# Attention scores from two fp32r parts in partition halves instead of three bf16 parts over 115 rows

## The chip, the cores and the metric

One Trainium2 chip, eight cores, one program that runs on all of them. The metric is the device time in microseconds of the slowest core. "DVE" is VectorE, "ACT" is ScalarE, "POOL" is GpSimd, "PE" is TensorE with "PEld" for its weight loads, "SP" is SyncE, which issues nearly all DMAs.

## The reference

A pre-norm transformer block on x of shape (2, 1024, 512) in float32: x + attention(layernorm(x)), then x + FFN(layernorm(x)).

```
q = rope(h @ Wq.T)  # 32 heads of 16;   k = rope(h @ Wk.T), v = h @ Wv.T  # 8 heads of 16
logits = q @ k.T / 4, causal;  attn = softmax(logits);  x = x + (attn @ v) @ Wo.T
x = x + (silu(h @ Wg.T) * (h @ Wu.T)) @ Wd.T   # inner width 1376
```

Wq and Wk are scaled so that scores are large; a score from plain bf16 operands would be too coarse, hence operands in parts.

## The kernel before

**Split.** Four cores share one sequence. Each computes keys and values for all 1024 tokens, and 256 queries of its own (32 of each block of 128). Four query heads share a key head, so for each of the 8 key heads n a core has 1024 query columns (`COLS`), in 8 groups g of 128 (4 heads x 32 tokens).

**Parts.** fp32r is a 4-byte type that TensorE multiplies in one pass with shortened precision. The projections use an upper and a lower fp32r part of each operand (three matmuls each). The scores use bf16: rotated queries and keys are split in three bf16 parts (ScalarE rounds, `part` L670; DVE subtracts, `rest` L948; POOL or DVE takes the last part, `last_part` L521 and L931). Key and query parts are stacked in 112 partition rows (`STACK`: key parts 0, 1, 2 against query part 0, again against query part 1, key part 0 against query part 2, 16 rows each), so one matmul gives the whole score.

**How stacks are made.** SP stores the parts in DRAM (`store_k` L378, `store_q` L395) and loads them again in stacked form (`load_k` L384: head 1, then heads 2 to 7 in three DMAs; `load_q` L401). DVE copies each query stack from `q_rows` into `q_stack` in group order (`stack_queries` L967). Head 0 doesn't wait for that: TensorE stacks it by matmuls with selection matrices (`first_keys` L1162, `first_queries` L1173) that POOL builds early (`set_picks` L588), and ScalarE copies the result (L682 to L692).

**Maxima and exponentials.** For a head, 8 maximum units g = 7 to 0 (`max_scores` L1219) give scores with the queries in partitions, 128(g+1) keys wide, in banks 0 to 3; DVE adds the mask and takes the row maximum (`max_unit` L955, line L964). POOL splits the 128x8 negated maxima in three bf16 parts by five small operations (`split_neg_max` L534). TensorE transposes them (`turn` L1247), ScalarE copies the 24x128 result (`neg_rows` L727) and issues a DMA that puts them as three rows under the query stack (rows 112 to 114, against rows of ones in `k_stack`). So the exponential matmuls (`exp_scores` L1254, keys in partitions, 115 rows) give score minus maximum at once; on diagonal blocks a matmul of 128 columns (L1267) adds the causal mask. ScalarE takes the exponential (L724) out of a ring of three banks (4 to 6), and `times_values` (L1271, line L1287, for the last head L1293) multiplies by the values in strips of 32 output columns, one strip for each query head.

**The order of the work.** It is written by hand. A head has 11 exponential units e = 0 to 10 of 512, 512, 512, 384, 512, 256, 512, 128, 512, 384 and 256+128 columns. `MAX_AFTER` (L113) puts maximum units behind them: after units 0 to 2 those of head n+1 with g = 3 to 0, after units 3, 4, 6, 8 those of head n+2 with g = 7 to 4. The turn of head n+1 follows unit 6. Values follow units 0, 1, 5, 7, 8, 9, 10. Each engine takes its instructions in program order, so a wait holds all that is behind it.

```
MAX_AFTER = {0: [(1, 3)], 1: [(1, 2), (1, 1)], 2: [(1, 0)], 3: [(2, 7)], 4: [(2, 6)], 6: [(2, 5)], 8: [(2, 4)]}
for n in range(NKV):
    for e in range(NU):
        exp_scores(n, e)
        for ahead, g in MAX_AFTER.get(e, []):
            if n + ahead < NKV:
                max_scores(n + ahead, g)
```

**Around it.** The rope steps r run over `ROPES` (L61): key chunk 0, query chunk 0, key chunk 1, query chunks 1, 2, 3. The last two are `LATE`: ScalarE moves them out of PSUM, DVE shuffles them and POOL multiplies and adds (`late_rotation` L498), before in the stretches of heads 0 and 1. While heads 2 to 7 run, SP loads the output weights and the first FFN weights, paced by the DMAs of the negated maxima (L459); ScalarE, POOL and DVE split them in parts. After the last head comes the output projection (L1305), the second layernorm, and the FFN (L1394, L1406), bound by TensorE.

Of the kernel before, what the change touches and what calls it, by code (L numbers as in the profile page):

```python
# [11 lines left out]

# [7 lines left out]
ALU = mybir.AluOpType  # L20
# [5 lines left out]
P = 128  # L26
# [15 lines left out]
PARTS = 3  # L42
TERMS = [PARTS, PARTS, 1]
STACK = sum(TERMS) * HD
STACKM = STACK + PARTS
SLOTS = 4
# [5 lines left out]
PAIR_OF_ONES = float(np.array([0x3F803F80], np.uint32).view(np.float32)[0])  # L52
# [12 lines left out]
SOON = (2, 3)  # L65
LATE = (4, 5)

# [20 lines left out]
def part2_count(r, by_dve):  # L88

    return sum((u in SOON) == by_dve for u in range(r + 1))  # L90

# [6 lines left out]
def ring_order():  # L98

    order = []  # L100
    for n in range(NKV):
        for e in range(NU):
            order.append(("exp", n, e))
            if e == TURN_AFTER and n + 1 < NKV:
                order.append(("turn", n + 1, 0))
    return order
# [31 lines left out]
def build(nc, x_keys, x_own, wqkv_t, wo_t, wgu_t, wd_t, cos_t, sin_t, masks, v_rows, out):  # L138

    with ExitStack() as ctx:  # L140
# [12 lines left out]
        k_first_ps = [ps[0:STACK, s, :] for s in (2, 3)]  # L153
        q_first_ps = [ps[0:STACK, s, :] for s in (0, 1)]
        neg_first_ps = [ps[0:STACKM, s, :] for s in (6, 7)]
# [25 lines left out]
        neg_max = sb("neg_max", [P, PARTS, ST], BF16)  # L181
        neg_max_t = sb("neg_max_t", [PARTS * ST, P], BF16)
# [17 lines left out]
        with ExitStack() as until_b:  # L200
# [1275 lines left out]
```

## Time and profile before

| | |
|---|---|
| median of three runs | 198.05 us (197.3 to 201.27) |
| the profiled execution, span of its slowest core (core 3) | 198.4 us |
| spans of the eight cores in it | 193.3 to 198.4 us |
| PE busy | 166.3 us, 84% |
| DVE busy | 121.4 us, 61% |
| ACT busy | 103.7 us, 52% |
| POOL busy | 86.2 us, 43% |

The span runs from the first to the last instruction of a core; the profile gives no other time of that execution. Stages on core 3: projections and rope until some 38 us, attention until some 137 us, the end of the projection and the layernorm until 147 us, the FFN to the end. A busy share is a mean over all of these; what a change in one stage is worth is read there.

### The profile page before, as it was taken

What the parts mean: (1) busy time and instruction counts of PE and PEld (TensorE: products, weight loads), DVE (VectorE), ACT (ScalarE), POOL (GpSimd) and SP (SyncE); (2) the same over time, 40 slices, a digit from 0 to 9 for tenths busy, and PEclk for the clock granted to TensorE, in tenths of its full rate; (3) what the DMA queues carried; (4) which work ended last, traced back from release to release, by engine and by line L of the source; (5) the groups of instructions that cost most, each with busy time, mean ns of one, the idle gap of its engine ahead of it and who ended that gap; (6) DMA issues with size and microseconds to landing.
All of it is one profiled execution on the core that took longest, in us unless ns stands there. A gap on an engine that the chain in (4) does not pass through costs nothing.

```text
span 198.4 us, 3847 instructions; the slowest of 8 cores (193.3 to 198.4 us)
## 1 busy us (share of the span) xinstructions
PE 166.3 (84%) x1388; PEld 111.7 (56%) x1388; DVE 121.4 (61%) x279; ACT 103.7 (52%) x219; POOL 86.2 (43%) x130
## 2 busy tenths in 40 slices
PE   5379986899407998959999996989679999999993
PEld 4267765586102443314344342555379999999992
DVE  2389698696714494965769956934843555664222
ACT  3389536815401687735597776665574444343121
POOL 8892579302060263462054627645000555666300
PEclk9999999999955999985999999999979999999998
DMA  5998000574880013449092950484200451000002
GB/s 126 280 288 285 2 5 0 191 147 113 158 141 1 1 43 94 116 128 297 21 241 85 241 184 3 143 229 132 85 3 0 106 134 41 0 0 2 3 0 106
DMA packets 21728, 20.71 MB, mean 104 GB/s; under 512 B 2461, under 2 KB 16285, under 8 KB 21709
## 3 DMA queue, kind: packets, MB, share of 16 engines
q1 hardware_dynamic: 21520, 20.42, 37.7%
q8 instruction: 11, 0.18, 0.4%
q10 hardware_dynamic: 189, 0.04, 0.1%
q14 instruction: 8, 0.07, 0.1%
HBM read 18.32 MB, written 2.10 MB: 103 GB/s over the span
## 4 chain that ended last, share of the span: by engine, by line
PE 55%; DMA 16%; DVE 8%; POOL 6%; issue 6%; SPq 5%; ACT 3%; ACTq 0%; POOLq 0%
PE banks L1394 17%; PE banks L1264 8%; PE banks L1406 8%; PE banks L1287 7%; PE banks L1237 7%; DMA k_stack<-k_rows_dram 6%; DMA q_stack<-neg_max_t 4%; DMA x_in<-in_x_keys 3%; DMA q_rows_dram<-q_parts 3%; PE banks L1305 2%; SPq L407 2%; DVE stats L865 2%; PE banks L1267 1%; SPq L398 1%; PE banks L1293 1%
## 5 line engine op out<-in xcount | busy, mean ns | idle before, releaser
L964 DVE CUSTOM_DVE_ANT_0 masked<-banks,mask 128x1024 bf16<-128x1024 f32 (+3 forms) x64 | 46.3, 752 | 21.6 <-PE banks L1237 21.3
L724 ACT ACTIVATE probs<-banks 128x512 f32<-128x512 f32 (+3 forms) x88 | 42.8, 524 | 31.7 <-PE banks L1267 26.3
L1264 PE MATMUL banks<-q_stack,k_stack 115*128 115x512 bf16 (+1 forms) x96 | 32.1, 350 | 4.5 <-DMA q_stack<-neg_max_t 3.0
L1237 PE MATMUL banks<-k_stack,q_stack 112*128 112x512 bf16 (+1 forms) x96 | 27.2, 354 | 10.3 <-DMA k_stack<-k_rows_dram 8.2
L1394 PE MATMUL banks<-xn_hi,up_hi 128*128 128x256 f32 (+1 forms) x88 | 25.5, 290 | 0.1
L1394 PE MATMUL banks<-xn_lo,up_hi 128*128 128x256 f32 (+1 forms) x88 | 25.4, 288 | 0.0
L1394 PE MATMUL banks<-xn_hi,up_lo 128*128 128x256 f32 (+1 forms) x88 | 25.3, 288 | 0.0
L1287 PE MATMUL banks<-probs,v_all 128*32 128x256 f32 (+7 forms) x448 | 24.7, 305 | 0.0
L584 POOL CAST wd_hi<-wd_raw 128x512 fp32r<-128x512 f32 (+1 forms) x8 | 9.7, 1211 | 29.6 <-PE banks L1406 29.6
L1264 PEld LDWEIGHTS banks<-q_stack,k_stack 115*128 115x128 bf16 x96 | 9.5, 99 | 22.1 <-ACT probs L724 9.5
L1237 PEld LDWEIGHTS banks<-k_stack,q_stack 112*128 112x128 bf16 x96 | 8.6, 104 | 19.5 <-DMA k_stack<-k_rows_dram 8.5
L1394 PEld LDWEIGHTS banks<-xn_hi,up_hi 128*128 128x128 f32 (+1 forms) x88 | 17.2, 195 | 0.9 <-issue 0.5
L1045 DVE TENSOR_TENSOR up_lo<-up_raw,up_hi 128x1024 fp32r<-128x1024 f32 (+1 forms) x11 | 14.2, 1295 | 5.3 <-ACT up_hi L756 5.2
L1394 PEld LDWEIGHTS banks<-xn_lo,up_hi 128*128 128x128 f32 (+1 forms) x88 | 17.2, 195 | 0.4
L1394 PEld LDWEIGHTS banks<-xn_hi,up_lo 128*128 128x128 f32 (+1 forms) x88 | 17.2, 195 | 0.0
L586 POOL TENSOR_TENSOR wd_lo<-wd_raw,wd_hi 128x512 fp32r<-128x512 f32 (+1 forms) x11 | 14.5, 1325 | 5.7 <-ACT wd_hi L765 5.1
L1115 DVE TENSOR_TENSOR prod<-banks,gate 128x256 f32<-128x256 f32 (+1 forms) x11 | 4.7, 424 | 19.0 <-PE banks L1394 10.2
L1287 PEld LDWEIGHTS banks<-probs,v_all 128*32 128x32 f32 x448 | 8.7, 111 | 10.8 <-issue 5.8
L1267 PE MATMUL banks<-hidden,ident 128*128 128x128 bf16 x64 | 13.7, 227 | 0.0
L756 ACT ACTIVATE up_hi<-up_raw 128x1024 fp32r<-128x1024 f32 (+1 forms) x8 | 8.3, 1038 | 8.9 <-PE banks L1394 8.9
L844 ACT ACTIVATE gate<-banks 128x256 f32<-128x256 f32 (+1 forms) x11 | 4.2, 384 | 15.5 <-PE banks L1394 15.5
L531 POOL TENSOR_TENSOR w_lo<-w_raw,w_hi 128x512 fp32r<-128x512 f32 x6 | 8.6, 1440 | 7.4 <-ACT w_hi L652 7.4
(158 smaller groups left out, 340.6 us busy)
## 6 DMA issues: line engine op xcount, KB each, us to landing
up_raw<-in_wgu_t SPq DMA_DIRECT2D x10, 512.0 KB, 6.2
wd_raw<-in_wd_t SPq DMA_DIRECT2D x10, 256.0 KB, 3.0
x_in<-in_x_keys SPq DMA_DIRECT2D x8, 256.0 KB, 6.9
q_rows<-q_rows_dram SPq DMA_DIRECT2D x8, 192.0 KB, 3.7
k_stack<-k_rows_dram SPq DMA_DIRECT2D x2, 576.0 KB, 9.4
w_raw<-in_wqkv_t SPq DMA_DIRECT2D x1, 1024.0 KB, 10.8
wo_raw<-in_wo_t SPq DMA_DIRECT2D x4, 256.0 KB, 3.8
k_rows_dram<-k_parts SPq DMA_DIRECT2D x2, 384.0 KB, 3.2
```

The costliest lines, as they stand in the source:

```text
L531: pool.tensor_tensor(w_lo[:, :, cols], w_raw[:, :, cols], w_hi[:, :, cols].bitcast(F32), ALU.subtract).then_inc(w_lo_done, 1)
L584: pool.tensor_copy(wd_hi[0:r, s, :], raw).then_inc(wd_hi_done, 1)
L586: pool.tensor_tensor(wd_lo[0:r, s, :], raw, wd_hi[0:r, s, :].bitcast(F32), ALU.subtract).then_inc(wd_lo_done, 1)
L724: act.activation(probs[:, (NS * n + j) % PRING, at:at + cols], ring_ps[i % ERING][:, 0:cols], ACT.Exp, scale=SCALE).then_inc(ring_read, 1)
L964: dve.tensor_tensor_reduce(masked[:, i % MRING, 0:w], max_ps[:, b0:b0 + w], mask[:, SEQ - w:], 1.0, NEG, ALU.add, ALU.max, maxima[:, n % 2 ...
L1045: dve.tensor_tensor(up_lo[:, s, :, :, 0:r].rearrange("p w k c -> p (w k) c"), up_raw[:, i % URAW, :, :, 0:r].rearrange("p w k c -> p (w k) ...
L1237: mm = pe.matmul(max_ps[:, b0 + k0:b0 + k1], q_stack[s][0:STACK, g * GCOLS:(g + 1) * GCOLS], k_stack[0:STACK, n, k0:k1], start=True, stop= ...
L1264: mm = pe.matmul(ring_ps[i % ERING][:, at:at + cols], k_stack[0:STACKM, n, t * P:(t + 1) * P], q_stack[s][0:STACKM, q0:q0 + cols], start=T ...
L1267: mm = pe.matmul(ring_ps[i % ERING][:, at:at + GCOLS], ident16[:, :], hidden[:, :], start=False, stop=True)
L1287: mm = pe.matmul(o_ps[rows, GR * t:].rearrange("p (g r) -> p g r", r=GR), v, head, start=(t == 0), stop=(t == ST - 1), skip_group_check=True)
L1394: mm = pe.matmul(bank[0:r, :], b[:, s, w, k, 0:r], x[:, k, :], start=(k == 0 and p == 0), stop=(k == KT - 1 and p == 2))
L1406: mm = pe.matmul(y_ps[a], h[0:r, i % 2, a * P:(a + 1) * P], w[0:r, s, :], start=False, stop=(i == IT - 1 and p == 2), skip_group_check=True)
```

## The change

Scores come from two fp32r parts (upper and lower) and three terms: key upper, lower, upper against query upper, upper, lower, 16 rows each. With the three rows of the negated maxima, which now lie first, a head has 51 rows. The stacks of heads 0, 1, 4, 5 lie in partitions 0 to 50, those of 2, 3, 6, 7 in 64 to 114. Keys go from `k_parts` straight into `k_stack`, three DMAs of 16 rows for a head (two times three for heads 0 and 1); queries still go through DRAM, in 4-byte elements. Head 0 is stacked like the others; the selection matrices and their matmuls and copies go. Query stacks are copied by DVE for heads 0 and 1, before the first maxima, and by POOL for the others. The negated maxima of a head are turned by eight matmuls of 128 columns in two banks, and ScalarE copies them into the stack in two copies, without a DMA. The mask of a diagonal block is added by a matmul over 64 rows of the head's half. Each maximum unit is now a generator, run behind its exponential unit's matmuls as before. The late rotations stand before the first maxima on POOL.

```diff
-PARTS = 3
-TERMS = [PARTS, PARTS, 1]
+PARTS = 2
+TERMS = 3
+KEY_PART = (0, 1, 0)
+QUERY_PART = (0, 0, 1)
+NEG_PARTS = 3
+ROWS = NEG_PARTS + TERMS * HD
+HALF = 64
...
+def half_of(n):
+    return HALF * ((n // 2) % 2)
+
+def slot_of(n):
+    return n // 4 * 2 + n % 2
...
-        q_stack = [sb(f"q_stack{s}", [P, COLS], BF16) for s in range(SLOTS)]
-        q_rows = [sb(f"q_rows{s}", [STACK, 2, GH, OWN], BF16) for s in range(2)]
-        k_stack = sb("k_stack", [P, NKV, SEQ], BF16)
+        q_stack = sb("q_stack", [P, 2, COLS], F32R)
+        q_rows = sb("q_rows", [P, 2, GH, OWN])
+        k_stack = sb("k_stack", [P, PAIRS, SEQ], F32R)
...
+        def stack_queries(engine, n):
+            rows = slice(half_of(n), half_of(n) + ROWS)
+            engine.wait_ge(q_in[n // 2], 16 * TERMS)
+            if n >= 4:
+                engine.wait_ge(ring_filled, RING_AT["exp", n - 4, NU - 1] + 1)
+            engine.tensor_copy(q_stack[rows, n % 2, :].rearrange("p (g h r) -> p h g r", h=GH, r=GR),
+                               q_rows[rows, n % 2, :, :].rearrange("p h (g r) -> p h g r", r=GR)
+                               ).then_inc(stack_done[n in DVE_STACKS], 1)
...
+            def stack_keys(n, cols):
+                row, slot, rows = half_of(n) + NEG_PARTS, slot_of(n), slice(HD * n, HD * (n + 1))
+                for term, part in enumerate(KEY_PART):
+                    sp.dma_start(k_stack[row + term * HD:row + (term + 1) * HD, slot, cols].bitcast(F32),
+                                 k_parts[rows, part, cols].bitcast(F32)).then_inc(k_in[n], 16)
+            def store_queries(c):
+                wait_lo(sp, ROPE_AT["q", c])
+                for part in range(PARTS):
+                    sp.dma_start(q_dram[c, part, :, :], q_parts[part][:, c, :].bitcast(F32)).then_inc(q_stored[c], 16)
+            def gather_queries(c):
+                row = half_of(2 * c) + NEG_PARTS
+                sp.wait_ge(q_stored[c], 16 * PARTS)
+                if c >= 2:
+                    wait_stack(sp, 2 * (c - 2) + 1)
+                for term, part in enumerate(QUERY_PART):
+                    to = q_rows[row + term * HD:row + (term + 1) * HD, :, :, :]
+                    sp.dma_start(to.rearrange("d i h t -> d (i h) t"),
+                                 q_dram[c, part, :, :].rearrange("(r d) t -> d r t", d=HD)).then_inc(q_in[c], 16)
...
+            stack_keys(0, slice(0, CHUNK))
+            store_queries(0)
+            stack_keys(1, slice(0, CHUNK))
+            gather_queries(0)
+            wait_lo(sp, ROPE_AT["k", 1])
+            stack_keys(0, slice(CHUNK, SEQ))
+            stack_keys(1, slice(CHUNK, SEQ))
+            store_queries(1)
+            stack_keys(2, slice(0, SEQ))
+            gather_queries(1)
+            stack_keys(3, slice(0, SEQ))
+            for c in range(2, QC):
+                store_queries(c)
+                for n in range(2 * c, 2 * c + 2):
+                    stack_keys(n, slice(0, SEQ))
+                gather_queries(c)
...
                 if n + 1 < NKV:
-                    sp.wait_ge(neg_in[(n + 1) % SLOTS], neg_count(n + 1))
+                    sp.wait_ge(ring_read, RING_AT["turn", n + 1, 1] + 1)
...
+            pool.memset(q_rows[:, :, :, :], 0.0).then_inc(const_set, 1)
...
-            set_picks()
...
+            for r in LATE:
+                late_rotation(r)
+            pool.wait_ge(lo_done[1], len(LATE))
+            stack_queries(pool, 2)
+            wait_stack(pool, 2)
             split_neg_max(0)
             for n in range(NKV):
                 if n + 1 < NKV:
                     split_neg_max(n + 1)
+                if n + 3 < NKV:
+                    pool.wait_ge(neg_split, 5 * (n + 2))
+                    stack_queries(pool, n + 3)
+                    wait_stack(pool, n + 3)
...
-            def neg_rows(n):
+            def neg_rows(n, b):
+                half, i = half_of(n), RING_AT["turn", n, b]
                 act.wait_ge(ring_filled, i + 1)
-                act.activation(neg_max_t[:, :], ring_ps[i % ERING][0:PARTS * ST, 0:P // 2].bitcast(BF16), ACT.Copy
-                               ).then_inc(ring_read, 1)
-                act.wait_ge(ring_read, i + 1)
-                act.dma_start(q_stack[s][STACK:STACKM, :].rearrange("m (g c) -> m g c", c=GCOLS), neg_max_t[:, :]
-                              ).then_inc(neg_in[s], 16)
+                act.activation(q_stack[half:half + NEG_PARTS, n % 2, b * CHUNK:(b + 1) * CHUNK],
+                               ring_ps[i % ERING][0:NEG_PARTS, :], ACT.Copy).then_inc(ring_read, 1)
...
-            rest(0)
-            rest(1)
+            lower(0)
+            lower(1)
...
+            for r in LATE:
+                rotate(r)
             dve.wait_ge(mask_set, 1)
-            dve.wait_ge(const_set, 3)
+            dve.wait_ge(const_set, 4)
+            stack_queries(dve, 0)
+            stack_queries(dve, 1)
...
-                    mm = pe.matmul(max_ps[:, b0 + k0:b0 + k1], q_stack[s][0:STACK, g * GCOLS:(g + 1) * GCOLS],
-                                   k_stack[0:STACK, n, k0:k1], start=True, stop=True)
-                mm.then_inc(scores_max, 1)
+                    mm = pe.matmul(max_ps[:, b0 + k0:b0 + k1], q_stack[half:half + ROWS, n % 2, g * GCOLS:(g + 1) * GCOLS],
+                                   k_stack[half:half + ROWS, slot, k0:k1], start=True, stop=True)
+                    if k1 == w:
+                        mm.then_inc(scores_max, 1)
+                    yield
...
-            def turn(n):
+            def turn(n, b):
...
+                for g in range(ST // 2):
+                    mm = pe.matmul(ring_ps[i % ERING][0:NEG_PARTS, g * P:(g + 1) * P], neg_max[:, :, b * ST // 2 + g], ident16[:, :],
+                                   start=True, stop=True)
+                mm.then_inc(ring_filled, 1)
...
                     if diagonal:
-                        mm = pe.matmul(ring_ps[i % ERING][:, at:at + GCOLS], ident16[:, :], hidden[:, :], start=False, stop=True)
+                        mm = pe.matmul(ring_ps[i % ERING][:, at:at + GCOLS], mask[half:half + HALF, SEQ - P:],
+                                       hidden[half:half + HALF, :], start=False, stop=True)
...
+                for _ in beside:
+                    pass
...
-            first_keys(0)
-            first_queries()
-            first_keys(1)
+            queries(2)
+            for k in range(KT):
+                values_by_rows(1, k)
+            queries(3)
+            for c in range(HALVES):
+                turn_values(c)
+            for g in range(ST - 1, -1, -1):
+                for _ in max_scores(0, g):
+                    pass
+            for g in range(ST - 1, ST // 2 - 1, -1):
+                for _ in max_scores(1, g):
+                    pass
+            for b in range(2):
+                turn(0, b)
```

## Rows read from the trace of the kernel before

**Rows 1.** Spans of the cores: the slowest of the eight.

```profile
core 3: 198.4 us, clock 0.946
```

**Rows 2.** The chain that ended last: start, duration in us, what held it.

```profile
36.75 2.24 DMA q_rows_dram<-q_parts
...
49.25 11.60 DMA k_stack<-k_rows_dram
...
73.95 3.39 DMA q_stack<-neg_max_t
...
83.17 5.12 DMA q_stack<-neg_max_t
...
155.44 2.87 PE banks L1394 x24
```

**Rows 3.** Windows of core 3, cut at the output copies.

```profile
core 3: us, PE busy (x) PEld busy (x) DVE busy (x) ACT busy (x) POOL busy (x), PEclk, DMA share, GB/s
52.70:60.90 8.20, 0.03 (x2) 0.02 (x2) 2.07 (x9) 0.81 (x2) 3.18 (x8) 0.58 0.75 126
61.70:70.40 8.70, 8.70 (x93) 3.47 (x92) 5.62 (x12) 5.09 (x12) 1.49 (x2) 0.86 0.01 3
70.40:79.40 9.00, 8.36 (x98) 3.66 (x97) 5.73 (x18) 6.75 (x16) 4.53 (x10) 1.00 0.28 74
79.40:91.60 12.20, 9.79 (x98) 3.91 (x97) 9.39 (x24) 6.56 (x15) 5.71 (x11) 0.86 0.52 155
91.60:101.60 10.00, 10.00 (x98) 4.12 (x99) 6.17 (x16) 6.80 (x16) 2.37 (x6) 0.83 0.51 130
101.60:118.80 17.20, 16.79 (x195) 7.23 (x194) 14.47 (x38) 13.13 (x31) 8.06 (x17) 1.00 0.67 193
118.80:128.80 10.00, 8.35 (x96) 3.93 (x95) 8.19 (x15) 6.66 (x16) 6.80 (x10) 1.00 0.22 71
```

**Rows 4.** Timeline of TensorE: first and fifth exponential unit of head 0.

```profile
50.26 0.38 PE L1264 MATMUL banks<-q_stack,k_stack 115*128 115x512 bf16 x1
...
61.71 0.63 PE L1264 MATMUL banks<-q_stack,k_stack 115*128 115x512 bf16 x1
```

**Rows 5.** DVE: timeline of two subtractions; the query stack copies; the maxima.

```profile
29.14 0.41 DVE L953 TENSOR_TENSOR x_in<-x_in,q_parts 128x256 f32<-128x256 f32 x1
...
33.96 0.86 DVE L953 TENSOR_TENSOR x_in<-x_in,k_parts 128x512 f32<-128x512 f32 x1 [0.70 <-ACT k_parts L675]
...
L973 DVE COPY q_stack<-q_rows x7: 421/427/1232, 45.7 to 108.4; 112x1024 bf16<-112x1024 bf16 x7
...
L964 DVE CUSTOM_DVE_ANT_0 masked<-banks,mask 128x1024 bf16<-128x1024 f32 (+3 forms) x64 | 46.3, 752 | 21.6 <-PE banks L1237 21.3
```

**Rows 6.** DMA issues: time of issue on SyncE, and median time to landing.

```profile
L392 SPq DMA_DIRECT2D k_stack<-k_rows_dram x6: 329/420/455, 41.0 to 49.2; - x6
...
39.01 1.84 SPq L407 DMA_DIRECT2D q_rows<-q_rows_dram  x3
...
q_rows<-q_rows_dram SPq DMA_DIRECT2D x8, 192.0 KB, 3.7
```

**Rows 7.** POOL: a copy to fp32r, ns min/median/max.

```profile
L568 POOL CAST attn_hi<-attn x3: 396/398/741, 88.3 to 128.7; 128x256 fp32r<-128x256 f32 x3
```

**Rows 8.** Timeline of TensorE around values; weight loads of the FFN (mean ns).

```profile
112.13 0.64 PE L1287 MATMUL banks<-probs,v_all 128*32 128x256 f32 x8
112.70 0.39 PE L1264 MATMUL banks<-q_stack,k_stack 115*128 115x512 bf16 x1
112.92 0.22 PE L1267 MATMUL banks<-hidden,ident 128*128 128x128 bf16 x1
...
133.44 0.50 PE L1305 MATMUL banks<-wo_hi,attn_hi 128*128 128x512 f32 x1
133.78 0.39 PE L1305 MATMUL banks<-wo_lo,attn_hi 128*128 128x512 f32 x1
134.01 0.40 PE L1305 MATMUL banks<-wo_hi,attn_lo 128*128 128x512 f32 x1
...
L1394 PEld LDWEIGHTS banks<-xn_hi,up_hi 128*128 128x128 f32 (+1 forms) x88 | 17.2, 195 | 0.9 <-issue 0.5
```

More of the change, by code:

```diff
@@ L13 @@
+import itertools
 from contextlib import ExitStack
@@ L85, in xn_count, with lo_count, stack_count @@
     return sum((u in DVE_TILES) == by_dve for u in range(t + 1))
-def part2_count(r, by_dve):
-    return sum((u in SOON) == by_dve for u in range(r + 1))
+def lo_count(r):
+    return sum((u in LATE) == (r in LATE) for u in range(r + 1))
+def half_of(n):
+    return HALF * ((n // 2) % 2)
+def slot_of(n):
+    return n // 4 * 2 + n % 2
+def stack_count(n):
+    return sum((u in DVE_STACKS) == (n in DVE_STACKS) for u in range(n + 1))
 def width(t):
@@ L98, in ring_order @@
 def ring_order():
-    order = []
+    order = [("turn", 0, 0), ("turn", 0, 1)]
     for n in range(NKV):
@@ L104, in ring_order @@
             if e == TURN_AFTER and n + 1 < NKV:
-                order.append(("turn", n + 1, 0))
+                order += [("turn", n + 1, 0), ("turn", n + 1, 1)]
     return order
@@ L1011, in _ @@
             add_sin(2)
-            rest(2)
-            last_part(2)
+            lower(2)
             rotate(3)
@@ L1256, in exp_scores @@
+            def exp_scores(n, e, beside):
+                i, half, slot = RING_AT["exp", n, e], half_of(n), slot_of(n)
                 ring_room(i)
-                if n == 0 and e < 2:
-                    pe.wait_ge(neg_first_copied, e + 1)
-                if n and e == 0:
-                    pe.wait_ge(neg_in[s], neg_count(n))
+                if e == 0:
+                    pe.wait_ge(ring_read, RING_AT["turn", n, 1] + 1)
+                    if n == 0:
+                        pe.wait_ge(mask_set, 2)
@@ L1261, in exp_scores @@
                 at = 0
                 for t, q0, cols in UNITS[e][1]:
+                    last = (t, q0, cols) == UNITS[e][1][-1]
                     diagonal = q0 == GCOLS * t
-                    mm = pe.matmul(ring_ps[i % ERING][:, at:at + cols], k_stack[0:STACKM, n, t * P:(t + 1) * P],
-                                   q_stack[s][0:STACKM, q0:q0 + cols], start=True, stop=not diagonal)
+                    mm = pe.matmul(ring_ps[i % ERING][:, at:at + cols], k_stack[half:half + ROWS, slot, t * P:(t + 1) * P],
+                                   q_stack[half:half + ROWS, n % 2, q0:q0 + cols], start=True, stop=not diagonal)
@@ L1266, in exp_scores @@
+                    if last and not diagonal:
+                        mm.then_inc(ring_filled, 1)
                     if diagonal:
-                        mm = pe.matmul(ring_ps[i % ERING][:, at:at + GCOLS], ident16[:, :], hidden[:, :], start=False, stop=True)
+                        mm = pe.matmul(ring_ps[i % ERING][:, at:at + GCOLS], mask[half:half + HALF, SEQ - P:],
+                                       hidden[half:half + HALF, :], start=False, stop=True)
+                        if last:
+                            mm.then_inc(ring_filled, 1)
@@ L1432, in core_tables @@
     later = np.tile(later, (1, GH))
-    masks = np.stack([later.T, later]).astype(np.float32)
+    pick = np.tile(np.eye(GR, dtype=np.float32), (1, GH))
+    masks = np.stack([later.T, np.concatenate([pick, 0 * pick] * 2)]).astype(np.float32)
     return (order, np.ascontiguousarray(np.tile(cos_t, (NKV, 1))), np.ascontiguousarray(np.tile(sin_t, (NKV, 1))),
```

324 lines of the change are left out of this document (63 added, 261 removed).

## The prediction

> **What bounds the kernel now.** I read the spans of the cores first: the slowest is core 3 with 198.4 us [rows 1]. The three runs shown have a median of 198.05 us, 0.2% beside that span; the page tells nothing of the time around the span, so one number stands for both. Next the chain of waits: from 49.25 us on it is held 11.60 us by the load of the key stacks, and twice more, 3.39 and 5.12 us, by the small transfer that puts the negated maxima under the query stack [rows 2]. Then the windows, cut where ScalarE starts to copy the output of each head; they price these waits. From 52.7 to 60.9 TensorE works 0.03 us, and its clock is 0.58 in the mean. Then follow 8.7 us (nine of eleven units of a head, clock 0.86), heads of 9.0, 12.2 and 10.0 us, two in 17.2, and one of 10.0 [rows 3]. The 12.2 holds the transfer of 5.12; behind it the clock is 0.83. In the 17.2, which nothing disturbs, PE is busy 16.8, DVE 14.5, ACT 13.1 and POOL 8.1: an undisturbed head is 8.6 us, bound by TensorE's order of work, with DVE next.
>
> **Part 1, the start.** Before, the first exponentials of head 0 begin at 50.26, the fifth unit at 61.71 [rows 4]; between, TensorE waited for the keys of head 2. I build the new start forward.
> - Key and query chunk 0 lose their third part. Their last piece is now the subtraction: query chunk 0 is ready at 29.55, key chunk 0 just before at 29.2; key chunk 1 at 34.7, near the end of its row, 34.82 [rows 5]. Then, one behind the other: DVE rotates query chunk 1 (two operations, 0.85) until 35.6, which frees the bank for the second half of the values; TensorE has 12 matmuls at 0.23 us for these, 38.3, and 12 at 0.12 for query chunk 3, 39.8 (pitches from rows 2 and 8); ScalarE moves it, DVE shuffles it, 0.5 each: 40.8. DVE's two new stack copies (51x1024, 4-byte) come behind. Nearest: 0.42 and 1.23 us for 112x1024 of 2-byte [rows 5]; 1.0 each, as the elements are wider: 41.9 and 42.9.
> - SyncE issues a key transfer in 0.42 us, a store or a gather in about 0.61 [rows 6]. Head 0's first half, query store and head 1's first half: 29.3 to 33.1. The store lands after 2.24 us [rows 2], the gather is issued by 36.0 and lands 3.7 later [rows 6]: 39.7. The second halves go out by 38.5 and land by 41. So head 0's maxima start at 42.9; by 46.3 us plus their read-outs for 8 heads they take some 6.5 [rows 5]: 49.4.
> - POOL copies stack 2 ahead of splitting head 0's maxima. That needs query chunk 1: ready near 37.4, stored by 39.8, landed at 42, keys of head 2 issued meanwhile, gather issued by 44, landed at 48. The copy of 1024 columns is 1.6 us by the cast of 256 in 0.40 and 3.0 by the same cast in 0.74 [rows 7]; I take 1.7, since DVE then reads PSUM: 49.7, a tie with the maxima. Splitting takes 1.6 (five operations of some 0.3), eight small matmuls 0.5, two row copies 1.1: first exponentials at 53.0. Four units need 2.1 to 2.3 us, as from 50.26 to 52.4 before: fifth unit at 55.3, against 61.71. **Saved: 6.4 us.** Ends: 9, if transfers land at once and DVE copies in 0.42; -2, if transfers run at a third of their rate (rival D).
> - Edits at nothing: POOL clears q_rows (under 2 us) but no longer builds the picks (19 operations); lower weights are wanted by TensorE only once the first half of x is turned. The late rotations now precede the stacks and end near 46.6, hidden by the wait for chunk 1; without that cover the first exponentials slip by the excess. The keys of head 4 are wanted near 70 and by the count of issues are in near 59. The output and FFN weights now queue behind four waits for gathers on SyncE, wanted from 80 on.
>
> **Part 2, the negated maxima.** The transfer goes; ScalarE writes the rows by two copies in place of a copy and an issue, about even. With T for a head: the 8.7 becomes 7.7 (8.7 x 0.86 = 7.5, and a little of Part 3), 9.0, 12.2, 10.0 and the two in 17.2 become T each. The last 10.0 stays: DVE's first weight splits and POOL's normalising stand in it, which the change leaves alone.
>
> **Part 3, T.** Of 8.6 us, 4.27 are columns of exponentials, masks and maxima (10,240 at 2.4 GHz), the rest values and the switching to and from their 32-column form.
> - Eight turns of 128 columns for one: 8 x 0.053 = 0.4 (bounds 0.3 to 0.9).
> - fp32r streams like bf16: 24 matmuls of 256 columns in 2.87 us, 0.12 each [rows 2], and 512 columns at 0.23 [rows 8]. But its first matmul behind values keeps 0.34 until the next start, 0.11 over the pitch, where bf16 keeps 0.22 for 512 columns, its stream [rows 8]. Seven such places a head: +0.7 (bounds 0 and 1.3; no fp32r row has 128 columns, and three matmuls a head do).
> - The halves. Heads n and n+2 lie always in different partition halves, n and n+1 every second time. No row shows row halves side by side; the nearest is the values, in 32-column strips: 8 matmuls of 256 columns in 0.57 us, 0.07 each, where one after another each needs 0.107 [rows 8]. So strips do run side by side. But order is kept: behind a diagonal the mask matmul uses the half of the exponentials, and the maximum matmul starts only with the mask (0.05 gained, five times); longer overlaps remain at units 1, 3, 4 and 6, about 0.65. Gained 0.9 (bounds 0 and 1.9, all maximum columns).
> T = 8.6 + 0.4 + 0.7 - 0.9 = 8.8.
>
> The page "TensorE: Matmul & The Clock Gate" of the Trainium skill, Part 3, says that matmuls in different row groups run concurrently, that a weight load overlaps matmuls in flight only then, and that starts keep program order. By it the maxima's loads hide, and T comes out near 8 (rival B); the trace shows side by side only for column strips.
>
> DVE loses copies of 0.42 to 1.23 us a head; its floor is near 14.5 / 2 less these, 6.6 to 7. POOL gains copies of 1.6 to 3.0 in heads 0 to 4; it is busy 8.1 of 17.2, so they find room, and where they don't the next turn waits for them. The FFN is not touched.
>
> **Sum.** 198.4 - 6.4 (start) - 1.0 - 0.2 - 3.4 - 1.2 + 0.4 (the stretches of rows 3 from 61.7 to 118.8) + 0.4 (switches of the last head) = **187.0 us**.
>
> **Rivals.**
> - *B, the halves overlap in full or weight loads hide.* T = 7.9; over 5.8 heads 0.9 each: 181.8. For: the values' strips. Against: the masks between, the turns.
> - *C, no overlap.* T = 9.9: 0.9 back, 0.2 for fp32r of 128 columns. 187.0 + 5.8 x 1.1 = 193.4. For: no row of row halves at all.
> - *D, the 16-row transfers are slow.* Between 52.7 and 60.9 the key loads over 48 rows moved 126 GB/s at a DMA share of 0.75, 168 at full share [rows 3]. If rate goes with the rows written, a third is left, some 60. 1.3 MB stand before the end of chunk 1's gather: 22 us from 31.5 and the stores: 56, first exponentials at 61, 8 late: 195. Against: runs of 1 to 4 KB, as long as before, and 16 of them at once.
>
> The page "SBUF — State Buffer" of the Trainium skill, Door 1, says that a transfer over 16 partitions reaches 4 of 16 ports and measured 104 GB/s. By that the gather lands near 49 and the sum moves by 1 us; no row here has 16 rows.
>
> - *E, slower than before.* Place: TensorE, every unit. The fp32r weight load (195 ns in the FFN, [rows 8]) isn't hidden between halves and masks: 24 a head. It decides from T = 8.8 + 11.4 / 6.7 = 10.5 on. With half of the loads bare and no overlap T = 8.8 + 2.3 + 0.9 = 12.0: 187 + 6.7 x 3.2 = 208. Against: the pitch of 0.12 with these very loads.
>
> **Chances.** Forecast A 0.46, B 0.20, C 0.20, D 0.08, E 0.06. A measurement tells about 2% from no change, 4 us: below 194.1 is faster, which takes A, B, most of C and a piece of D: 0.85. Within 2%: 0.09. Slower: 0.06, E. The range leaves out E, the far end of D and the deep end of B: 180 to 195.5.
>
> **What would show it.** No gap of TensorE at 52 to 61; first exponentials near 53, fifth unit near 55; no transfer in the chain between 60 and 120; 8.8 us where 12.2 and 10.0 stood; the maximum matmul of unit 1 starting within 0.05 of the exponentials ahead of it in odd heads (A, B) or 0.22 behind (C). D shows as POOL waiting for q_rows beyond 50, E as pitches near 0.4 and T above 10.5. I am wrong if the first exponentials come after 57 or T is outside 7.9 to 9.9.

## The result, and the profile after

The changed kernel takes 234.12 us (median of 4 runs, 232.65 to 235.66) against 199.66 us for the kernel before on the same chip (4 runs): ratio 1.181, 95% interval 1.170 to 1.192. The forecast was 187.0, faster. The profiled execution has a span of 230.9 us on core 5.

The spans of the cores, with the mean granted clock of TensorE:

```profile
core 3: 230.5 us, clock 0.730
...
core 5: 230.9 us, clock 0.709
```

Core 3 had 0.946 before [rows 1]. The page's chain, shares of the span by engine and then by line:

```profile
PE 82%; DVE 7%; issue 3%; ACT 2%; DMA 2%; POOL 2%; SPq 1%
PE banks L1147 20%; PE banks L1176 15%; PE banks L1276 14%; PE banks L1113 7%; PE banks L1288 7%; PE banks L1194 4%; PE banks L1131 3%; PE banks L1152 3%; PE banks L1059 2%; DMA x_in<-in_x_keys 2%; DVE x_in L880 1%; PE banks L1087 1%; PE banks L1052 1%; PE banks L1182 1%; PE banks L1067 1%
```

The transfers that held the kernel before (11.60, 3.39 and 5.12 us, [rows 2]) are gone, as meant. TensorE itself is the chain. The windows of core 5 (columns as in [rows 3]) say how it works:

```profile
40.00:42.00 2.00, 1.29 (x6) 0.66 (x4) 1.72 (x3) 1.31 (x5) 1.16 (x2) 0.96 0.57 103
42.00:44.00 2.00, 1.79 (x4) 1.00 (x4) 1.91 (x5) 0.24 (x1) 1.65 (x3) 0.50 0.93 178
...
52.00:64.00 12.00, 11.49 (x64) 6.71 (x68) 5.95 (x16) 6.14 (x12) 2.13 (x6) 0.50 0.45 90
70.00:85.00 15.00, 15.00 (x106) 8.51 (x105) 5.91 (x17) 7.57 (x16) 2.12 (x6) 0.50 0.01 2
98.00:113.00 15.00, 15.00 (x106) 8.51 (x107) 6.20 (x18) 7.92 (x17) 3.39 (x7) 0.50 0.34 89
...
162.00:164.00 2.00, 2.00 (x5) 1.61 (x6) 0.00 (x0) 0.00 (x0) 0.00 (x0) 0.50 0.00 0
164.00:166.00 2.00, 2.00 (x22) 0.92 (x22) 0.00 (x0) 0.63 (x2) 0.00 (x0) 0.82 0.00 0
166.00:168.00 2.00, 2.00 (x12) 1.24 (x15) 0.00 (x0) 1.18 (x3) 1.44 (x2) 1.00 0.00 0
```

From 42 us on the granted clock of core 5 is 0.50, that is 1.2 GHz, and it stays there until 165 us, with PE busy 15.00 of 15.00. The other cores fall between 43 and 46 us and come back between 159 and 164. It comes back when the output projection has put matmuls of 128 rows and 128 stationary columns into the stream. In 70 to 85 DVE is busy 5.91 of 15, ACT 7.57, POOL 2.12: nothing else is near its limit. In the kernel before, the same heads ran at 1.00, but for dips behind its stalls (0.58, 0.86 and 0.83 in the windows of [rows 3]), each of which it left again. The page "TensorE: Matmul & The Clock Gate" of the Trainium skill, Part 1, lets the clock follow how busy TensorE has been; this trace shows a PE that is 100% busy and stays at half clock, so busy time in the profile is not by itself what that clock follows.

Where the 43.9 us between 187.0 and 230.9 lie can be read from ScalarE's copies of each head's output (three of the seven):

```profile
68.98 0.47 ACT L701 ACTIVATE o_sums<-banks,half_rows 128x256 f32<-128x256 f32 x1
...
83.84 0.47 ACT L701 ACTIVATE o_sums<-banks,half_rows 128x256 f32<-128x256 f32 x1 [0.45 <-PE banks L1176]
...
155.63 0.47 ACT L701 ACTIVATE o_sums<-banks,half_rows 128x256 f32<-128x256 f32 x1
```

By the forecast's terms the first copy stood at 55.3 + 7.7 = 63.0, the seventh at 63.0 + 5 x 8.8 + 10.0 = 117.0, and 70.0 behind it (69.6 before, from 128.8 to 198.4, and 0.4). Measured: the first 6.0 late, 86.65 for the next six where 54.0 were forecast (32.6 more, 14.44 a head), 75.3 behind, 5.3 more. 6.0 + 32.6 + 5.3 = 43.9. But for the 0.6 by which the fifth unit came late, it stands where the clock is at 0.50, or close behind; from the start of the FFN on, core 5 needs what core 3 needed before (51.2 and 51.5 us). The start itself is on time: the chain of core 5,

```profile
49.94 0.90 PE banks L1113 x2
50.84 0.53 PE banks L1131 x4
51.37 0.02 issue
51.40 1.07 ACT q_stack L689 x2
52.47 0.04 issue
52.51 0.79 PE banks L1147
```

begins the exponentials at 52.51 (forecast 53.0; 50.26 before), and the fifth unit at 55.9 (forecast 55.3; 61.71 before, [rows 4]).

### The profile page after: what moved, and what is told of

It reads as the page before. It is cut to its first block, busy times and chain, and to the rows that moved or that the text cites. A ratio compares the mean times of both kernels' runs of the same rounds, so it can differ in the third digit from the quotient of the medians.

```text
span 230.9 us, 3867 instructions; the slowest of 8 cores (227.9 to 230.9 us)
## 1 busy us (share of the span) xinstructions
PE 212.7 (92%) x1411; PEld 147.0 (64%) x1411; DVE 117.0 (51%) x272; ACT 108.0 (47%) x216; POOL 81.9 (35%) x115
## 3 DMA queue, kind: packets, MB, share of 16 engines
q1 hardware_dynamic: 21408, 19.60, 32.6%
## 4 chain that ended last, share of the span: by engine, by line
PE 82%; DVE 7%; issue 3%; ACT 2%; DMA 2%; POOL 2%; SPq 1%
PE banks L1147 20%; PE banks L1176 15%; PE banks L1276 14%; PE banks L1113 7%; PE banks L1288 7%; PE banks L1194 4%; PE banks L1131 3%; PE banks L1152 3%; PE banks L1059 2%; DMA x_in<-in_x_keys 2%; DVE x_in L880 1%; PE banks L1087 1%; PE banks L1052 1%; PE banks L1182 1%; PE banks L1067 1%
## 5 line engine op out<-in xcount | busy, mean ns | idle before, releaser
L1147 PE MATMUL banks<-q_stack,k_stack 51*128 51x512 f32 (+1 forms) x96 | 58.7, 649 | 0.7 <-ACT q_stack L689 0.7
L1113 PE MATMUL banks<-k_stack,q_stack 51*128 51x512 f32 (+2 forms) x96 | 45.4, 586 | 2.4 <-DVE maxima L899 2.3
L1147 PEld LDWEIGHTS banks<-q_stack,k_stack 51*128 51x128 f32 x96 | 27.6, 296 | 27.9 <-ACT probs L682 20.1
L1176 PE MATMUL banks<-probs,v_all 128*32 128x256 f32 (+7 forms) x448 | 38.0, 446 | 0.0
L1113 PEld LDWEIGHTS banks<-k_stack,q_stack 51*128 51x128 f32 x96 | 25.3, 307 | 7.2 <-DVE maxima L899 5.3
L1152 PE MATMUL banks<-hidden,mask 64*128 64x128 bf16 x64 | 20.4, 319 | 0.0
L536 POOL TENSOR_SCALAR neg_max<-maxima 128x8 bf16<-128x8 f32 x8 | 2.2, 279 | 44.8 <-PE banks L1147 31.3
L1176 PEld LDWEIGHTS banks<-probs,v_all 128*32 128x32 f32 x448 | 11.3, 144 | 10.4 <-ACT probs L682 3.3
L965 DVE TENSOR_TENSOR up_lo<-up_raw,up_hi 128x1024 fp32r<-128x1024 f32 (+1 forms) x11 | 13.2, 1201 | 5.2 <-ACT up_hi L708 5.1
L1152 PEld LDWEIGHTS banks<-hidden,mask 64*128 64x128 bf16 x64 | 8.9, 139 | 8.4 <-issue 6.5
L566 POOL TENSOR_TENSOR wo_lo<-wo_raw,wo_hi 128x512 fp32r<-128x512 f32 x4 | 5.1, 1266 | 23.4 <-ACT wo_hi L713 23.4
```

Source lines behind the costliest of these rows:

```text
L965: dve.tensor_tensor(up_lo[:, s, :, :, 0:r].rearrange("p w k c -> p (w k) c"), up_raw[:, i % URAW, :, :, 0:r].rearrange("p w k c -> p (w k) ...
L1113: mm = pe.matmul(max_ps[:, b0 + k0:b0 + k1], q_stack[half:half + ROWS, n % 2, g * GCOLS:(g + 1) * GCOLS], k_stack[half:half + ROWS, slot, ...
L1147: mm = pe.matmul(ring_ps[i % ERING][:, at:at + cols], k_stack[half:half + ROWS, slot, t * P:(t + 1) * P], q_stack[half:half + ROWS, n % 2, ...
L1152: mm = pe.matmul(ring_ps[i % ERING][:, at:at + GCOLS], mask[half:half + HALF, SEQ - P:], hidden[half:half + HALF, :], start=False, stop=True)
L1176: mm = pe.matmul(o_ps[rows, GR * t:].rearrange("p (g r) -> p g r", r=GR), v, head, start=(t == 0), stop=(t == ST - 1), skip_group_check=True)
```

## The experiments

Two theories to begin with. **R**: matmuls over 51 rows leave the clock down, which the pauses of the start had lowered. **S**: the pauses of the start alone do it. Then more: **F**, the type fp32r does it; **G**, the small matmuls and changes of form do; **RT**, rows and type together. The clock is read in windows, T (a head) from the copies of each head's output, as above.

**1. All rows.** Four query stacks, zero in the half that isn't a head's, score and mask matmuls over all 128 partitions; nothing left out.

```diff
-q_stack = sb("q_stack", [P, 2, COLS], F32R)
+q_stack = sb("q_stack", [P, 4, COLS], F32R)       # cleared by POOL
-pe.matmul(..., k_stack[half:half + ROWS, slot, t * P:(t + 1) * P], q_stack[half:half + ROWS, n % 2, ...]
+pe.matmul(..., k_stack[:, slot, t * P:(t + 1) * P], q_stack[:, n % 4, ...]
```

> Changed kernel, but every score matmul and the mask matmul contract over all 128 partitions; the other half of a query stack is zero, so scores are the same. The two halves can no longer run side by side, and head 0 waits for the keys of head 2 as well. Theory R (matmuls over 51 rows leave TensorE at 1.2 GHz): the granted clock is 1.00 between 65 and 120 us, a head takes 8.7 to 9.6 us, total 186 to 196 us. Theory S (the pauses before the first exponentials drop the clock and the slow attention never wins it back): clock stays 0.50, heads 15 us and more, total 235 to 250. Theory F (4-byte operands in the scores are the cause): as S.

Measured: 208.17 us (four runs, 204.99 to 208.65), against 201.13 before on that chip: 26 us less than the changed kernel for more rows in each matmul, though the first exponentials start 2 to 6 us later (55.91 for 53.65 on core 1), as head 0 now waits for the keys of head 2. Windows of core 1:

```profile
52.00:60.00 8.00, 6.95 (x24) 4.92 (x25) 4.93 (x16) 3.28 (x6) 0.39 (x2) 0.50 0.49 96
60.00:68.00 8.00, 8.00 (x72) 4.38 (x71) 4.06 (x8) 4.44 (x10) 1.74 (x5) 0.93 0.24 49
80.00:100.00 20.00, 20.00 (x208) 11.62 (x207) 13.45 (x36) 15.01 (x32) 10.04 (x19) 1.00 0.51 130
```

The clock falls in the start as in the changed kernel, and comes back at 61 us (61 to 65 on the eight cores). That is R's clock, but not its time of 186 to 196. T is 10.18: with no halves side by side, a head costs 1.6 more than the 8.6 of before (rival C said 1.3). So even at full clock this form is no gain.

**2. Only the exponentials and masks over all rows**, the maxima over 51.

> As the run with full rows, but the maximum matmuls keep 51 rows; only exponential and mask matmuls contract over 128. Theory R with a share of rows that has to be reached: somewhere between, clock 1.00 for most of attention if half of the score columns on full rows are enough (total 188 to 200), or 0.50 all through (230 to 240) if not. Theories S and F: 0.50 all through.

Measured: 269.68 us (one run), beyond every expected number; clock 0.50 until 185 to 200, T = 20.08. Half of the columns over all rows do not bring the clock back here. The head is also 5.6 us longer than the 14.44 at the same clock above. The halves no longer run side by side; that the changes between 51 and 128 rows cost the rest is an inference, and no run takes it apart.

**3. A warm start.** Bf16 matmuls of 128 rows and 256 columns, three or four behind each maximum matmul ahead of the first exponentials; nothing left out.

```diff
 for _ in max_scores(0, g):
-    pass
+    fill(3)
```

> Changed kernel, with 3 or 4 extra matmuls of 256 columns over 128 rows into an unused half bank behind each maximum matmul that runs before the first exponentials, nothing else. Theory S: the clock is 1.00 when the exponentials start and stays so, total 185 to 192. Theory R: 1.00 until about 50, then it falls in the first heads and stays 0.50 until the output projection, total 226 to 234.

Measured: 240.11 us (one run), no gain. The added matmuls themselves put the first exponentials of core 5 at 59.2, for 52.5. Windows of cores 5 and 7:

```profile
core 5: us, PE busy (x) PEld busy (x) DVE busy (x) ACT busy (x) POOL busy (x), PEclk, DMA share, GB/s
44.00:60.00 16.00, 15.07 (x85) 8.11 (x85) 8.70 (x22) 1.67 (x4) 3.06 (x8) 1.00 0.71 144
60.00:80.00 20.00, 19.81 (x139) 11.41 (x137) 10.67 (x29) 10.97 (x23) 4.25 (x12) 0.53 0.19 48
...
core 7: us, PE busy (x) PEld busy (x) DVE busy (x) ACT busy (x) POOL busy (x), PEclk, DMA share, GB/s
44.00:60.00 16.00, 15.07 (x86) 7.91 (x85) 9.03 (x23) 1.48 (x3) 3.74 (x9) 1.00 0.69 137
60.00:80.00 20.00, 19.66 (x215) 11.62 (x215) 12.74 (x37) 14.69 (x31) 4.25 (x12) 1.00 0.19 48
...
118.00:136.00 18.00, 17.35 (x111) 9.27 (x115) 7.29 (x10) 8.95 (x20) 7.05 (x11) 0.52 0.36 103
```

With the clock at 1.00 when the exponentials start, it still falls 1 to 3.3 us into them on six cores, later on core 2 (98) and core 7 (119, 1.8 us behind its last maximum matmul). S falls. Core 7 shows the T of 51 rows at full clock, 9.34 and 9.08 in turn, by its copies:

```profile
70.60 0.47 ACT L701 ACTIVATE o_sums<-banks,half_rows 128x256 f32<-128x256 f32 x1
...
79.94 0.47 ACT L701 ACTIVATE o_sums<-banks,half_rows 128x256 f32<-128x256 f32 x1
...
89.02 0.47 ACT L701 ACTIVATE o_sums<-banks,half_rows 128x256 f32<-128x256 f32 x1
```

So T is 9.2 where 8.8 was forecast.

**4. The kernel before, with its maxima over 48 rows** (bf16; the smaller terms of the maxima are left out).

> Kernel before, with the maximum matmuls over the first 48 rows only (query part 0 against all key parts; leaves out the smaller terms of the maxima, the exponentials keep 115 rows). bf16 throughout, no fp32r in the scores. Theory R, if rows of the maximum matmuls alone are enough to lose the clock: 0.50 after the stall at 61 and heads of 13 to 15 us, total 225 to 240; if the 115-row exponentials hold it: as before, 197 to 200. Theory F: as before.

Measured: 221.0 us (three runs, 214.92 to 228.66), between the expected numbers. The clock comes back later: between 72 and 103 us on the eight cores, where the kernel before has it back between 63 and 67. On core 5 it is 0.50 until 100 us and 0.93 in 100 to 120. Fewer rows delay the clock in bf16 too, with no other part of the change. On core 3, where it is back at 73, T is then 9.3, for 8.6 before with the same columns, type and clock: maxima over 48 rows between exponentials over 115 cost 0.7 us a head by themselves.

**5. The changed kernel, score operands read as bf16**, 51 rows (the lower 16 bits are left out).

```diff
+q_top = q_stack.bitcast(BF16)[..., upper of two];  k_top likewise
-pe.matmul(..., k_stack[half:half + ROWS, ...], q_stack[half:half + ROWS, ...]
+pe.matmul(..., k_top[half:half + ROWS, ...], q_top[half:half + ROWS, ...]
```

> The changed kernel, but the score matmuls (maxima and exponentials) read the upper two bytes of each stack element as bf16, over the same 51 rows: what it leaves out is the lower 16 bits of the operands. The stacks, masks and order stay. It holds the row count and changes only the type. Theory R (51 rows leave TensorE at 1.2 GHz, whatever the type): clock 0.50 from about 44 to beyond 150, a head 14 to 14.5 us (the type is worth at most 0.7 of 14.5), total 228 to 234. Rival F (the fp32r type is what the clock falls on): clock back at 1.00 by 65 and a head 8.4 to 9.2 us, total 190 to 200. The short key load and the direct start are the same in both, first exponentials near 52.5.

Measured: 204.57 us (two runs), neither number. The clock does come back: on five cores at 61, as with full rows, on core 6 at 70, on core 1 at 73, and on core 5, the slowest, at 87. Windows of core 5; the last two are from another cut of it:

```profile
52.00:68.00 16.00, 15.27 (x118) 5.81 (x117) 7.63 (x24) 9.26 (x19) 2.13 (x6) 0.50 0.58 119
68.00:84.00 16.00, 16.00 (x126) 5.52 (x123) 8.50 (x22) 9.12 (x21) 4.28 (x13) 0.50 0.01 2
84.00:92.00 8.00, 7.79 (x91) 3.06 (x89) 6.06 (x17) 5.97 (x13) 4.24 (x6) 0.79 0.47 134
92.00:108.00 16.00, 15.15 (x202) 6.32 (x202) 11.94 (x31) 13.74 (x30) 9.00 (x18) 1.00 0.62 172
...
116.00:124.00 8.00, 7.08 (x63) 2.61 (x62) 6.09 (x16) 5.61 (x12) 3.81 (x8) 0.64 0.09 22
124.00:132.00 8.00, 8.00 (x58) 3.70 (x56) 2.78 (x3) 4.41 (x9) 4.13 (x4) 0.50 0.70 210
```

And it does not hold: on all eight cores it falls to 0.50 again for 14 to 20 us, 1.4 to 2.9 us behind the last maximum matmul (118.2 behind 116.8 on core 5). From there on nothing runs beside the exponentials in the other half; that this is the reason is argued, not shown. R as stated falls: the type counts as well. So does F by itself, since fp32r ran at 1.00 in experiment 1. T at full clock is 8.61 (copies of core 1, 77.00 to 111.43), so fp32r costs 0.6 of the 9.2.

**6. Two bf16 matmuls of 128 rows and 256 columns ahead of each exponential unit**; nothing left out.

> The changed kernel with two bf16 matmuls of 128 rows and 256 columns put ahead of each exponential unit's own, into the ring bank that the unit then overwrites: 22 extra matmuls a head, nothing left out. At full clock they are 22 x 0.107 = 2.4 us a head, at 1.2 GHz 22 x 0.213 = 4.7. Theory R (the clock comes back when enough of the work goes over all rows): clock 1.00 from about 65 on, a head 9.2 + 2.4 = 11.6 us, total 208 to 216, so that more work takes less time. Rival N (something else in the changed order keeps the clock down, the row count only went along with it): clock stays 0.50, a head 14.5 + 4.7 = 19.2, total 262 to 270. In between, as with the exponentials alone over 128 rows, where the clock stayed down: also above 255.

Measured: 269.47 us (three runs), by its slowest core the number of N. Core by core the profiled execution shows both of the expected courses: on core 1 the clock is back at 65 us, on core 5 at 91, and core 4 (span 266.6, clock 0.747) kept the low clock longest, until 173. At full clock T is 13.0, not 11.6: the fill costs 3.8 a head, not 2.4. This fill brings the clock back, but not reliably, and even the fastest core (223.3 us) stays far behind the kernel before.

**8. The cost by itself.** Eight blocks of 512-column matmuls between the last values and the last residual.

```diff
 times_values(NKV - 1, NS - 1)
+block(36, 51 rows, fp32r); block(36, 51 rows, fp32r, halves in turn); block(36, 51 rows, bf16); block(60, 128 rows, fp32r)
+block(60, 51 rows, fp32r); block(60, 128 rows, bf16); block(60, 51 rows, bf16); block(60, 51 rows, fp32r, halves in turn)
```

> The disputed cost by itself: the changed kernel, with eight blocks of 512-column matmuls between the last values and the last residual, nothing else on TensorE between them; the operands are the output weights, read as fp32r or (upper two bytes) as bf16. The blocks: 1) 36 of 51 rows fp32r, 2) 36 of 51 rows fp32r in alternating halves, 3) 36 of 51 rows bf16, 4) 60 of 128 rows fp32r, 5) 60 of 51 rows fp32r, 6) 60 of 128 rows bf16, 7) 60 of 51 rows bf16, 8) 60 of 51 rows fp32r in alternating halves. One matmul is 0.213 us at full clock and 0.427 at half. Nothing of the kernel is left out. The clock is at 0.50 when block 1 starts. Theory R (rows decide, in a pure stream too): 0.50 through blocks 1 to 3, 1.00 within block 4 or just behind, down to 0.50 in block 5, up in 6, down in 7. Theory RT (rows and type together, as the run with bf16 over 51 rows suggests): 0.50 in blocks 1 and 2, up in 3 or 4, down in 5, up in 6, stays 1.00 in 7, down in 8. Rival G (a pure stream keeps any clock; what holds it down are the small matmuls, masks and switches between forms, in which the array stands idle though PE counts as busy): 1.00 within block 1 and from there to the end; total 234 + about 85 = 319 us, against 234 + 110 to 130 by the other two. If the halves run side by side, blocks 2 and 8 take half the time per matmul.

Measured: 333.78 us (two runs), between the expected sums. Block 1 starts at 172.2 at full clock, not at half as expected, since the clock had come back in the output projection. Windows of core 0, blocks 1 and 2, then 4 to 8:

```profile
172.00:176.00 4.00, 4.00 (x33) 3.24 (x34) 3.29 (x10) 2.11 (x4) 0.00 (x0) 1.00 0.76 197
176.00:180.00 4.00, 4.00 (x12) 3.11 (x11) 0.00 (x0) 0.00 (x0) 0.00 (x0) 0.56 0.00 0
180.00:184.00 4.00, 4.00 (x14) 3.09 (x13) 0.00 (x0) 0.00 (x0) 0.00 (x0) 0.50 0.00 0
184.00:188.00 4.00, 4.00 (x27) 3.07 (x25) 0.00 (x0) 0.00 (x0) 0.00 (x0) 0.66 0.00 0
188.00:192.00 4.00, 4.00 (x24) 2.05 (x23) 0.00 (x0) 0.00 (x0) 0.00 (x0) 1.00 0.00 0
...
204.00:208.00 4.00, 4.00 (x19) 3.31 (x18) 0.00 (x0) 0.00 (x0) 0.00 (x0) 1.00 0.02 4
...
220.00:224.00 4.00, 4.00 (x12) 3.06 (x12) 0.00 (x0) 0.00 (x0) 0.00 (x0) 0.60 0.00 0
224.00:228.00 4.00, 4.00 (x11) 3.07 (x10) 0.00 (x0) 0.00 (x0) 0.00 (x0) 0.50 0.00 0
...
236.00:240.00 4.00, 4.00 (x19) 1.73 (x18) 0.00 (x0) 0.00 (x0) 0.00 (x0) 1.00 0.00 0
...
256.00:260.00 4.00, 4.00 (x11) 1.41 (x10) 0.00 (x0) 0.00 (x0) 0.00 (x0) 0.50 0.00 0
...
264.00:268.00 4.00, 4.00 (x32) 3.19 (x32) 0.00 (x0) 0.00 (x0) 0.00 (x0) 0.85 0.00 0
```

PE is busy 4.00 of 4.00 in all of them, so nothing differs but the form. Blocks 1 and 5, 51 rows of fp32r in one half: the clock falls to 0.50 within the block on all eight cores, 4 to 7 us into block 1 and 6 to 13 us into block 5. Block 2, the same matmuls in alternating halves: it rises within the block on all eight. In block 8 they run two at a time, 38 in 4 us on core 7 where one after another are 19 at the same clock:

```profile
252.00:256.00 4.00, 4.00 (x38) 3.24 (x38) 0.00 (x0) 0.00 (x0) 0.00 (x0) 1.00 0.00 0
```

Blocks 4 and 6, 128 rows of either type: 1.00 in block 4, back to 1.00 within block 6. Block 7, 51 rows of bf16: 1.00 for all of its 13.2 us on seven cores, down after 9 us on core 0. In one half that is RT; but three cores lost the clock only 13 us into block 5, so a block of this length hardly tells bf16 from fp32r by itself. Over both halves RT was wrong, as was R: both had block 2 at 0.50 and a fall in block 8, and the clock rose in block 2 on every core and in block 8 on the one that was down. G is out as the sole cause: a pure stream without switches falls as well.

**10 and 11. Exponentials and maxima matmul by matmul**, to have more of them side by side; 11 with the warm start.

```diff
 at += cols
+next(beside, None)
```

> The changed kernel with one edit: behind each exponential matmul (and its mask) comes one maximum matmul of the unit that was to follow, in place of all of them behind the unit. The maxima of head n+2 always lie in the other partition half from the exponentials of head n, those of head n+1 every second time. In the blocks of one form, 51-row fp32r matmuls in one half lowered the clock from 1.00 to 0.50, and the same in alternating halves ran two at a time (38 in 4 us at full clock) and brought it back from 0.50 to 1.00. Theory H (what counts for the clock is how much of the array's rows works, and side by side they fill it): with 18 of 36 column groups of the maxima beside exponentials a head at half clock falls from 14.5 to 12 or 13 us, and the clock comes back on most cores, between 60 and 110; then a head is 8.4 to 9.2; total 195 to 215 us. Rival M (masks on half the rows, the turns and the values, whose order stays, stand between, so the overlap that is won is small): clock stays 0.50 until the output projection, a head 13.5 to 14.5, total 225 to 235. Rival W (interleaving only adds switches and waits of exponentials for DVE's reads of the maxima): over 235.

> The same edit, together with the fill of the early maxima: three or four bf16 matmuls of 128 rows and 256 columns behind each maximum matmul of heads 0 and 1 ahead of the first exponentials (nothing left out), which kept the clock at 1.00 until about 60 in the run with the fill alone; there it then fell to 0.50 on six of eight cores, a head took 9.2 us at full clock, and the total was 240. Theory H: with maxima and exponentials side by side the clock holds on more cores or comes back sooner; a head at full clock is 8.4 to 9.0; total 195 to 215, no core at 0.50 for more than 20 us between 60 and 130. Rival M: the clock falls at about 62 as before on most cores: total 230 to 240.

Measured: 236.07 us (two runs) and 240.39 us (one), T as in the changed kernel (14.44 on core 5), but these two tell nothing of H against M. A unit, all but a head's last, holds a single exponential matmul, so the edit leaves the order as it was; they count as repeats of the changed kernel and of experiment 3. And the timeline of the changed kernel shows that the halves are already side by side where they can be:

```profile
104.37 0.79 PE L1147 MATMUL banks<-q_stack,k_stack 51*128 51x512 f32 x1
104.38 0.79 PE L1113 MATMUL banks<-k_stack,q_stack 51*128 51x512 f32 x1
104.97 0.33 PE L1152 MATMUL banks<-hidden,mask 64*128 64x128 bf16 x1
104.97 0.30 PE L1113 MATMUL banks<-k_stack,q_stack 51*128 51x128 f32 x1
```

**7 and 9. The kernel before, with its keys loaded in more steps.** The changed kernel's real gain was the stall of 52.7 to 60.9 [rows 3], and that needs no other form of matmul. In 7, head 2's keys are loaded by themselves, ahead of the gather of query chunk 1; in 9 also head 3's, and all later keys wait until that gather has landed.

The edit of 9, without its semaphores (7 has `slice(3, NKV)` in place of the last two slices, one load for it, and no wait):

```diff
-HEADS_LOADED = [slice(1, 2), slice(2, NKV)]
+HEADS_LOADED = [slice(1, 2), slice(2, 3), slice(3, 4), slice(4, NKV)]
 store_q(1)
-load_q(1)
 load_k(1)
+load_q(1)
+sp.wait_ge(q_in[1], 16 * PARTS)
+load_k(2)
+load_k(3)
```

> The kernel before, with one edit of its own: the keys of head 2 are loaded by themselves (three DMAs of 16 to 48 rows, issued between the store and the load of query chunk 1), and heads 3 to 7 behind it in three more. The load of heads 2 to 7 in one held the chain 11.60 us, of which 52.7 to 60.9 was idle of TensorE. Theory: head 2's keys (0.23 MB) land by 51 to 54, the idle of 8 us shrinks to 1 to 3, the clock is back at 1.00 some 5 us earlier, and later heads have their keys by 65: 198 - 5 to 7 = 191 to 194 us against 198 to 200, ratio 0.965 to 0.975. Rival Q (the query stack 2 is as late as the keys, or DMA bandwidth only moves the wait from head 2 to head 3): stall still over 5 us, ratio 0.99 to 1.00. Rival K (the clock is down through the first heads anyway, since the start's pauses have already dropped it, and the saved idle is given back): ratio 0.98 to 1.00 with clock 0.5 in 52 to 65.

> The kernel before with the keys of head 2, of head 3 and of heads 4 to 7 loaded in three steps, the latter two only once the second query chunk has landed. With head 2 alone ahead (0.9748 of before) the gather of that chunk still took 6.96 us on core 5, next to 1.1 MB of keys that nobody waited for yet, where 3.6 is usual, and on cores 2, 3, 5 and 7 the clock still fell to 0.50 for some us between 52 and 64. Theory: the gather lands in 3.6 to 4, the first wait behind shrinks by 3 us on those cores, fewer of them lose the clock; the slowest core gains 2 to 4 us: 189 to 191 us, ratio to before 0.950 to 0.965. Rival (head 3's keys then come late: they land near 57 to 59 and are wanted near 60, and any slip is paid there): ratio 0.97 to 0.985.

Measured: 192.94 us, ratio to before 0.975 (0.969 to 0.981), and 192.27 us, ratio 0.958 (0.953 to 0.963). The ratios are the theories', not the rivals'; the time of 9 is above the 189 to 191 expected. They go by the kernel before on the same chip (198.88 and 200.33). Both are clear of no change; only that of 9 is clear of 2%. The gather of query chunk 1 in the chains, of 7 on core 5:

```profile
49.25 6.96 DMA q_rows<-q_rows_dram
```

and of 9 on core 7:

```profile
47.98 4.27 DMA q_rows<-q_rows_dram
```

On cores 0, 2, 5 and 7 of experiment 9 the clock stays at 1.00 through attention, until 132 us; the rest dip between 53 and 62. Version 9 beats both kernels.

## Why the prediction was wrong, point by point

- **The step that failed** is the clock of T. Part 3 took 8.6 us from a stretch at 1.00, added and took away columns, and never asked whether a matmul over 51 rows, in place of 115, keeps the clock. Full rows bring it back (experiment 1: 208 for 234 us), a warm start does not keep it (3), and one block of that form lowers it with nothing else around (8). 14.44 us a head at 0.50 against 9.2 at 1.00 (core 7 of experiment 3) is 5.2 us, six times 31; with the first head and the end (5.4 of the 6.0, and 5.3, for the most part at 0.50) it is nearly all of the 43.9.
- **The start** came out on time, 52.51 and 55.9 for 53.0 and 55.3, but in part by luck. Head 0's maxima began at 40.2 for 42.9 and were read by 46.8 for 49.4, POOL's stack copy took 1.03 us for 1.7, and the splits were done at 48.9. The turns still began only at 50.8, since TensorE had four maximum units of head 1 ahead of them, with the clock at 0.50 (the chain above). The sum left these units out; that and the early maxima cancelled. An issue of a key transfer took 0.6 us, not 0.42, and the landings made it up (2.5 us). The saving is real and was spent at once.
- **D** was far off: the 16-row gather landed in 3.6 us. **Part 2** was right: no transfer in the chain from 40 to 170.
- **Part 3 at full clock.** Fp32r: 0.7 forecast, 0.6 measured (9.2 against 8.61). Overlap of halves: 0.9 forecast, 1.0 measured (10.18 less 9.2). Still T came out 9.2, not 8.8: with the turns at 0.4 as forecast, 0.6 is left over. The other two forms can't place it, since the two terms were taken from them. The turns, the row copies or a switch between row counts may hold it; experiment 4 measured 0.7 for mixing 48 and 115 rows in the kernel before, and the sum had no such term. It was not taken apart. By T = 9.2 the sum would be about 189.
- That **order is kept** was wrong between halves. In 104.37 to 104.97 above the mask stands ahead of the maximum matmul in the program; the maximum matmul starts 0.01 us behind the exponentials, the mask 0.59 later. The page "TensorE: Matmul & The Clock Gate" of the Trainium skill, Part 3, has starts in program order; these records show otherwise, and the measurement decides.
- **E**, the slower side, was reached for another reason: not by bare weight loads at T = 12, but with the whole engine at half clock. The prediction gave being slower the 0.06 of this one mechanism; a chance for the clock was missing.

What stays open: why type and rows act together, and at how many rows between 51 and 115 the clock would hold. The runs give forms and clocks, not what the chip counts; and whether an order with both halves always filled would hold the clock in this kernel was not tried, as experiment 10 did not make one.

## What to carry to other kernels

Before cutting a matmul from 115 rows to 51, look for a stretch of the trace in which such a form runs alone, or time a block of it by itself: at the lower clock the same head cost 14.44 us for 9.2. Keep the rows, or try to fill the other half with work that really runs beside it, which held the clock in a block of its own (experiment 8) and was not reached in this kernel. And take the cheap part of a change (here, whose keys are loaded first) separately: it was worth 4% where the whole cost 18%.

## What the runs showed of the hardware

- 51-row fp32r matmuls of 512 columns back to back take the clock from 1.00 to 0.50 after 4 to 13 us on all eight cores, with PE busy all the time; bf16 did so on one of eight in a block of 13.2 us, and in the kernel of experiment 5 on all eight, behind the last maxima.
- The same fp32r matmuls in alternating partition halves run two at a time and raise the clock from 0.50 to 1.00.
- Between partition halves, starts leave the program order: a matmul of the other half started 0.01 us behind the exponentials, the mask matmul that stands ahead of it 0.60 behind them.
- Units of 128 rows and units of 51 rows in turn (experiment 2) gave T = 20.08 us for a head at 0.50, where 51 rows alone gave 14.44. At 1.00, units of 115 and of 48 rows in turn (experiment 4) gave 9.3, where 115 and 112 gave 8.6.
